# Graph network on one core: own rows and leaky ReLU of two dense layers taken from TensorE and ScalarE to VectorE

### What does this kernel compute?

```python
x = _layernorm(x + _L0_gnn_ref(...))   # two GCN convolutions
x = _layernorm(x + _L1_gnn_ref(...))   # attention
x = _layernorm(x + _L2_gnn_ref(...))   # relations
x = _layernorm(x + _L3_gnn_ref(...))   # messages and update

# relations, h_nb from the edges; without edges h_nb is 0
out = leaky_relu((nfeat + h_nb) @ res_fc_w.T, 0.01) + leaky_relu(nfeat * h_nb @ res_fc2_w.T, 0.01)
# update, aggregated from the edges; without edges it is 0
out = relu(concat([nodes, aggregated]) @ uW1 + ub1) @ uW2 + ub2
```

### What does the change do?

In the relation and update layers PE no longer adds the own rows. DVE adds them (`add_rows`): it reads the sum from PSUM and the loaded rows and writes `n_total` to SBUF, which ACT's squares and DVE's scaling then read in place of PSUM. In the relation layer ACT copies the projection out of PSUM (`n_plain`), DVE takes the leaky ReLU (`leak`), and PE multiplies by the centring pair alone. The loaded rows' buffer is released by the addition as well as by the transpose.

```diff
-    slope_pair = sb(ctx, "slope_pair", [P, 2, D])
-    bent_pair = sb(ctx, "bent_pair", [P, 2, D])
...
     def load(self, sp, n):
+        if self.added_rows:
+            if n >= AHEAD:
+                sp.wait_ge(self.added[n - AHEAD], self.added.done(n - AHEAD))
...
     def sum_up(self, pe, n):
+        elif self.layer == "relations":
+            pe.wait_ge(self.leaked[n], self.leaked.done(n))
         else:
             pe.wait_ge(self.bent[n], self.bent.done(n))
-        if not self.gcn:
+        if self.added_rows:
+            if n >= 2:
+                pe.wait_ge(self.added[n - 2], self.added.done(n - 2))
+        elif not self.gcn:
...
-                    nc.tensor.matmul(to[:, pair(q)], rows_s[:, pair(q)], slope_pair[:, :, :].rearrange("k j d -> k (j d)"),
-                                     start=(q == 0), stop=False, skip_group_check=True)
-                    last = nc.tensor.matmul(to[:, pair(q)], hidden[:, pair(q)], bent_pair[:, :, :].rearrange("k j d -> k (j d)"),
-                                            start=False, stop=True, skip_group_check=True)
+                    last = nc.tensor.matmul(to[:, pair(q)], hidden[:, pair(q)], cen_pair[:, :, 0:D],
+                                            start=(q == 0), stop=True, skip_group_check=True)
                     continue
-                nc.tensor.matmul(to[:, pair(q)], rows_s[:, pair(q)], cen_pair[:, :, 0:D], start=False, stop=False,
-                                 skip_group_check=True)
...
     def bend(self, act, n):
-            nc.scalar.activation(self.hidden[:, n % 2, :], self.hidden_t[:, :], ACT.Relu).then_inc(self.bent[n], 1)
+            nc.scalar.activation(self.plain[:, n % 2, :], self.hidden_t[:, :], ACT.Copy).then_inc(self.bent[n], 1)
 
     def squares(self, act, n):
+        if self.added_rows:
+            act.wait_ge(self.added[n], self.added.done(n))
+            nc.scalar.activation(self.square[:, n % 2], self.total[:, n % 2], ACT.Square, scale=0.125).then_inc(self.squared[n], 1)
+            return
...
+    def leak(self, dve, n):
+        dve.wait_ge(self.bent[n], self.bent.done(n))
+        if n >= 2:
+            dve.wait_ge(self.summed[n - 2], self.summed.done(n - 2))
+        nc.vector.scalar_tensor_tensor(out=self.hidden[:, n % 2, :], in0=self.plain[:, n % 2, :], scalar=SLOPE,
+                                       in1=self.plain[:, n % 2, :], op0=ALU.mult, op1=ALU.max).then_inc(self.leaked[n], 1)
+
+    def add_rows(self, dve, n):
+        dve.wait_ge(self.summed[n], self.summed.done(n))
...
+        nc.vector.tensor_tensor(self.total[:, n % 2].rearrange("p j d -> p (j d)"), self.sum_t[n % 2][:, :],
+                                self.rows[:, n % AHEAD].rearrange("p j d -> p (j d)"), ALU.add).then_inc(self.added[n], 1)
...
     def scale_rows(self, dve, n):
+        if self.added_rows:
+            nc.vector.tensor_tensor(self.res[:, n % 4], self.total[:, n % 2], over_width(self.scale[:, n % 2], P, ROWS, D),
+                                    ALU.mult).then_inc(self.ready[n], 1)
+            return
...
 # relation stage, DVE's order
-                    over_turns((powers_nodes, 2, BLOCKS), (scale_conv, 3, BLOCKS), (add_terms, 3, BLOCKS), (invert_nodes, 2, BLOCKS),
-                               (scale_nodes, 2, BLOCKS), (sum_up, 1, BLOCKS), (scale, 0, BLOCKS))
+                    over_turns((add_nodes, 2, BLOCKS), (scale_conv, 3, BLOCKS), (powers_nodes, 2, BLOCKS), (add_terms, 3, BLOCKS), (sum_up, 1, BLOCKS),
+                               (leak_nodes, 1, BLOCKS), (invert_nodes, 2, BLOCKS), (scale_nodes, 2, BLOCKS), (scale, 0, BLOCKS))
 # update stage, DVE's order
-                    over_turns((powers_nodes, 2, BLOCKS), (powers, 2, BLOCKS), (ease, 2, BLOCKS), (invert_nodes, 2, BLOCKS),
+                    over_turns((add_nodes, 2, BLOCKS), (powers_nodes, 2, BLOCKS), (powers, 2, BLOCKS), (ease, 2, BLOCKS), (invert_nodes, 2, BLOCKS),
```

More of the change, by code:

```diff
@@ L295, in build @@
         rest9 = sb(c, "rest9", [9, 2, 513])
-        slope = sb(c, "slope", [P, D])
-        slope_mean = sb(c, "slope_mean", [P, 2])
         pick9 = sb(c, "pick9", [9, 3])
@@ L519, in _ @@
                 settle()
[L520 to L523, removed]
                 vec.tensor_scalar(bent2[:, :], cen2[:, 0:D], 1.0 - SLOPE, None, ALU.mult).then_inc(*v.one())
[L525 to L534, removed]
                 vec.tensor_copy(m_w2t[:, :], made_t[1][0:D, 128:256]).then_inc(*v.one())
@@ L690, in __init__ @@
             self.gcn, self.mlp = gcn, mlp
+            self.added_rows = layer in ("relations", "update")
             self.out_width = W1 if gcn else D
@@ L706, in __init__ @@
                 self.hidden = sb(c, "n_hidden", [P, 2, 512])
+                self.plain = sb(c, "n_plain", [P, 2, 512])
+                self.leaked = sig.get("n_leaked")
+            if self.added_rows:
+                self.total = sb(c, "n_total", [P, 2, ROWS, D])
+                self.added = sig.get("n_added")
             if gcn:
@@ L844, in copy @@
             act.wait_ge(self.turned[n], self.turned.done(n))
-            if n >= 4:
-                act.wait_ge(self.summed[n - 4], self.summed.done(n - 4))
+            if self.layer == "relations":
+                if n >= 4:
+                    act.wait_ge(self.projected[n - 4], self.projected.done(n - 4))
+            else:
+                if n >= 4:
+                    act.wait_ge(self.summed[n - 4], self.summed.done(n - 4))
             nc.scalar.activation(self.turned_s[:, n % 4, :], self.turned_t[:, :], ACT.Copy).then_inc(self.copied[n], 1)
@@ L859, in bend @@
                     act.wait_ge(self.convolved[n - 2], self.convolved.done(n - 2))
+            elif self.layer == "relations":
+                if n >= 2:
+                    act.wait_ge(self.leaked[n - 2], self.leaked.done(n - 2))
             else:
@@ L866, in bend @@
             else:
-                nc.scalar.activation(self.hidden[:, n % 2, :], self.hidden_t[:, :], ACT.Relu).then_inc(self.bent[n], 1)
+                nc.scalar.activation(self.plain[:, n % 2, :], self.hidden_t[:, :], ACT.Copy).then_inc(self.bent[n], 1)
         def squares(self, act, n):
-            act.wait_ge(self.summed[n], self.summed.done(n))
             if n >= 2:
                 act.wait_ge(self.powered[n - 2], self.powered.done(n - 2))
+            if self.added_rows:
+                act.wait_ge(self.added[n], self.added.done(n))
+                nc.scalar.activation(self.square[:, n % 2], self.total[:, n % 2], ACT.Square, scale=0.125).then_inc(self.squared[n], 1)
+                return
+            act.wait_ge(self.summed[n], self.summed.done(n))
             nc.scalar.activation(self.square[:, n % 2].rearrange("p (g j) d -> p g j d", g=2), self.sums(n)[:, :, :, 0:D], ACT.Square,
@@ L894, in copy_conv @@
                                   ).then_inc(self.conv_copied[n], 1)
+        def leak(self, dve, n):
+            dve.wait_ge(self.bent[n], self.bent.done(n))
+            if n >= 2:
+                dve.wait_ge(self.summed[n - 2], self.summed.done(n - 2))
[3 more added lines that the diff above has]
+            dve.wait_ge(self.summed[n], self.summed.done(n))
+            if n >= 2:
+                dve.wait_ge(self.ready[n - 2], self.ready.done(n - 2))
+            if n >= 2:
+                dve.wait_ge(self.squared[n - 2], self.squared.done(n - 2))
+            nc.vector.tensor_tensor(self.total[:, n % 2].rearrange("p j d -> p (j d)"), self.sum_t[n % 2][:, :],
+                                    self.rows[:, n % AHEAD].rearrange("p j d -> p (j d)"), ALU.add).then_inc(self.added[n], 1)
         def powers(self, dve, n):
@@ L1372, in add_terms, with leak_nodes, add_nodes @@
                         nc.vector.tensor_tensor(terms[:, n % 4], conv[:, n % 4], rooted[:, n % 4], ALU.add).then_inc(terms_made[n], 1)
+                    def leak_nodes(n):
+                        nodes.leak(dve, n)
+                    def add_nodes(n):
+                        nodes.add_rows(dve, n)
                     def powers_nodes(n):
```

### What did one profiled run look like?

The page is one execution under the profiler, slowest core; times in us unless marked ns, Lnnn a source line. Parts: engine busy times, 40 slices in busy tenths (PEclk is TensorE's granted clock), DMA queues, the critical chain, the costliest instruction groups (busy, mean ns, idle before and its releaser), DMA issues. The chain is left out here.

```text
span 6578.7 us, 79250 instructions
## 1 busy us (share of the span) xinstructions
PE 5458.9 (83%) x25043; PEld 3398.9 (52%) x25043; DVE 3310.7 (50%) x6337; ACT 1897.7 (29%) x3531; POOL 3026.5 (46%) x3149
## 2 busy tenths in 40 slices
PE   5998662999999995999778888888888886888887
PEld 3776441777677772566634444444444443444444
DVE  5554331666555554455556565555655553333332
ACT  2554331444333331211101222222222222222222
POOL 3776777666444445654031111111111101777777
PEclk9998775999999997555598888888888887888887
DMA  5997442888655553443122111122212101222221
GB/s 148 288 290 217 125 126 49 212 219 221 160 138 138 137 133 80 100 103 88 43 66 49 46 48 49 46 48 50 50 47 51 45 23 49 61 68 60 60 60 40
DMA packets 1169633, 662.85 MB, mean 101 GB/s; under 512 B 965594, under 2 KB 973386, under 8 KB 1169220
## 3 DMA queue, kind: packets, MB, share of 16 engines
q1 hardware_dynamic: 1068868, 568.72, 32.0%
q0 software_dynamic: 100352, 89.06, 7.0%
HBM read 397.49 MB, written 262.73 MB: 100 GB/s over the span
## 5 line engine op out<-in xcount | busy, mean ns | idle before, releaser
L2058 POOL DMA_INDIRECT r_got<-x_table,slot_idx x392 | 370.8, 946 | 1755.5 <-DVE r_rows L2248 1477.3
L2144 PE MATMUL r_proj_t<-r_masked,rel_pair 128*128 128x512 f32 x1960 | 869.9, 599 | 0.0
L2275 DVE SCALAR_TENSOR_TENSOR r_masked<-r_kind,r_both_t 128x512 f32<-128x512 int32 x980 | 656.4, 685 | 259.3 <-PE r_proj_t L2144 252.9
L1127 ACT ACTIVATE s_square<-s_sum_t 128x256 f32<-128x256 f32 x392 | 150.5, 384 | 1981.0 <-PE s_sum_t L2182 1257.4
L900 DVE TENSOR_REDUCE n_power<-n_square 128x8 f32<-128x512 f32 x392 | 268.9, 686 | 845.3 <-ACT n_square L873 845.3
L2144 PEld LDWEIGHTS r_proj_t<-r_masked,rel_pair 128*128 128x128 f32 x1960 | 372.2, 194 | 429.0 <-issue 400.5
L2350 POOL DMA_INDIRECT m_rows<-x_table,slot_idx x392 | 377.5, 963 | 443.7 <-POOLq L2048 324.5
L1410 POOL DMA_INDIRECT b_rows<-h_table,slot_idx x392 | 370.7, 946 | 410.1 <-PE b_rows_t L1453 286.1
L1852 POOL DMA_INDIRECT t_got<-x_table,slot_idx x392 | 376.8, 961 | 248.4 <-issue 107.3
L1229 POOL DMA_INDIRECT a_got<-node_table,src_idx x392 | 371.7, 948 | 191.0 <-issue 99.7
L1050 POOL DMA_INDIRECT node_table<-slot_info,put_slot x392 | 386.0, 985 | 154.5 <-issue 127.6
(11 more groups left out here) (357 smaller groups left out, 11752.3 us busy)
## 6 DMA issues: line engine op xcount, KB each, us to landing
n_rows<-x_table SPq DMA_DIRECT2D x294, 256.0 KB
x_table<-n_res SPq DMA_DIRECT2D x196, 256.0 KB
node_table<-n_wide SPq DMA_DIRECT2D x98, 272.0 KB, 3.8
x_table<-n_res SPq DMA_DIRECT2D x98, 260.0 KB
h_table<-n_conv SPq DMA_DIRECT2D x98, 256.0 KB
x_table<-s_res SPq DMA_DIRECT2D x196, 128.0 KB
n_rows<-in_x_dram SPq DMA_DIRECT2D x97, 256.0 KB
out_dram<-n_res SPq DMA_DIRECT2D x97, 256.0 KB
```

What stands on the lines that cost most here:

```text
L2058: nc.gpsimd.indirect_dma_start(out=got[:, n % RING, t, :], out_offset=None, in_=x2_table, in_offset=bass.IndirectOffsetOnAxis(ap=slot_idx[ ...
L2144: nc.tensor.matmul(proj_t[n % 2][:, :], rel_pair[:, r, :], masked[:, r, :], start=False, stop=(r == RELS - 1), skip_group_check=True).then ...
L2275: nc.vector.scalar_tensor_tensor(out=masked[:, r, :], in0=kind[:, n % 3, :], scalar=float(r), in1=both_t[:, :], op0=ALU.is_equal, op1=ALU. ...
```

### How fast was the old version?

| | |
|---|---|
| median of 3 runs | 6569.19 us (6562.54 to 6571.18) |
| the profiled execution | 6580.47 us |
| its span | 6578.7 us |
| mean granted TensorE clock | 0.84 |
| PE busy | 5458.9 us (83%) |
| DVE busy | 3310.7 us (50%) |
| ACT busy | 1897.7 us (29%) |
| relation stage (its sums on PE, L831 and L833), turns counted at | 1140 to 1725 us of the span |
| update stage (its sums on PE, L836 and L839), turns counted at | 1733 to 2497 us of the span |

### Did it help?

Change in run time: +3.0%.

| | before | after |
|---|---|---|
| median of 8 runs each | 6570.67 us (6561.35 to 6580.16) | 6766.16 us (6747.54 to 6776.76) |
| ratio | | 1.030, 95% interval 1.0287 to 1.0313 |
| span of the profiled execution | 6578.7 us | 6767.1 us |
| mean granted TensorE clock | 0.84 | 0.785 |
| first to last product of the relation stage's sums | 1146.0 to 1709.8: 563.8 us | 1141.3 to 1675.0: 533.7 us |

The change costs 3%. The relation stage is 30 us shorter, the update stage 234 us longer. The other stages moved little: from the last product of the update stage to the end it was 4082 us and is 4072 us.

What follows compares the result with a forecast made beforehand. PE was taken to bound both stages, with DVE becoming the relation stage's bound after the change. Savings of 20 us (relation) and 69 us (update) gave 6569 - 89 = 6480 us, range 6430 to 6550 in 8 of 10 cases.

Steps and rivals of the forecast that it cites:

- The relation stage: Relation layer's stage: DVE becomes the bound at about 5.6 us a turn, 0.2 us saved 98 times, 20 us.
- The step that failed: Update layer's stage: PE keeps the bound and saves 0.7 us a turn, 98 times, 69 us.
- The size of the removed work: Both stages: eight PE instructions fewer a turn, four pairs, worth about 0.9 us a turn in either.
- The route to a slower time: Both stages: PE waiting for DVE, clock about 0.75, 70 us lost in relation, update gain eaten; about 6600 us; slower 0.15.
- wait for ACT's squares: Relation stage: DVE waits inside a turn from its addition through ACT's squares to its reduction; 0.4 us left uncovered.
- The prices of DVE: DVE's addition in both stages and leaky ReLU in one: 0.65 us each, from a 691 ns scaling, some overlap.
- The 0.2 us a turn taken off: Update stage: 0.2 us of the 0.9 us lost to the addition ahead of ACT's squares and the next bend.

### Why was the prediction wrong?

**The forecast** was 6480 us, within 6430 to 6550: 20 us saved in the relation stage and 69 us in the update stage, both from 6569 us. Measured were 6766.16 us, against 6570.67 us before. The relation stage came out near its forecast; the update stage took 234 us more.

**The main cause.** The change made the kernel slower because, with eight fewer instructions a turn, TensorE lost its full clock for the whole update stage. The granted clock there fell from 0.97 to 0.56, that is, half rate nearly all the time, and the stage went from 763 to 997 us although PE had less to do. Shown by taking product and addition apart: with the removed instructions put back, multiplying the rows by zeros, and DVE's addition kept, the stage took 766 us at a clock of 0.95; with neither the product on PE nor the addition on DVE it took 991 us at 0.56. With work of the same amount at another place of the turn it took 805 us at 0.92.

**The step that failed** is the one for the update stage: "PE keeps the bound. Of 0.9 us I take off 0.2 us", 0.7 us saved in each of 98 turns. PE did keep the bound, but all that it still had to do was priced at the clock of the kernel before. The forecast was 69 us saved; 234 us were lost. The sixteen 64-column products of a turn, which nobody touched, take 3.67 us in the kernel after where the granted clock is 0.50 (2222.01 to 2225.62 us) and 2.00 us where it is 1.00 for a moment (2233.11 to 2235.04 us).

The size of the removed work was right. In the trace of before the sums of a turn in the update stage run from the first to the second of these lines (start, length):

```profile
2103.50 0.49 PE L836 MATMUL n_sum_t<-cen_pair,n_turned_s 128*128 128x128 f32 x2
...
2106.33 0.20 PE L1464 MATMUL s_sum_t<-split,b_root 9*128 9x65 bf16 x1
```

That is 2.83 us at a clock of 1.00. In the kernel after, in the turn with the full clock, they run from 2233.11 to 2235.04 us, 1.93 us. The difference is the 0.9 us of the forecast, and it was lost many times over by the clock.

**The route to a slower time** was named, with about 6600 us: PE, made to wait for DVE, would see its clock fall to about 0.75 in the relation stage, and a like drop would eat the gain of the update stage. Its outcome was right in kind, and its cause was not. No wait for DVE was there in the update stage: PE is recorded busy 250.00 of 250 us, and leaving the addition out changed the stage by 7 us. It also placed the danger in the relation stage, where PE does idle after the change (busy 188 of 200 us) and its clock stayed at 1.00. So idle time of PE, seen as a busy share, did not tell which stage would lose its clock; a stage without any did. The sum of that route was also too low by its own terms: 70 us lost in the relation stage alone make about 6640 us, and the update stage's 7.76 us less 0.9, divided by 0.75, are 9.1 us a turn, which is not a gain eaten but some 135 us more lost.

**The relation stage** was forecast well: DVE becomes its bound, at about 5.6 us a turn instead of 5.78, for 20 us. Of the 5.6 us, 5.15 were to be DVE's work and 0.4 its wait for ACT's squares. The timeline of DVE after the change shows a turn from one addition to the next (start, length):

```profile
1499.63 0.69 DVE L913 TENSOR_TENSOR n_total<-n_sum_t,n_rows 128x512 f32<-128x512 f32 x1
1500.47 0.43 DVE L1388 TENSOR_TENSOR a_conv<-a_conv_t,inv_last 128x256 f32<-128x256 f32 x1
1501.07 0.69 DVE L920 TENSOR_REDUCE n_power<-n_square 128x8 f32<-128x512 f32 x1 [0.18 <-ACT n_square L873]
1501.68 0.42 DVE L1396 TENSOR_TENSOR a_terms<-a_conv,a_rooted 128x256 f32<-128x256 f32 x1
1502.01 1.27 DVE L1381 TENSOR_TENSOR_SCAN a_scan<-a_same,a_scan,a_rows_t 128x512 f32<-128x512 bf16 x1
1503.20 0.67 DVE L903 SCALAR_TENSOR_TENSOR n_hidden<-n_plain 128x512 f32<-128x512 f32 x1
1503.78 0.19 DVE L926 RECIPROCAL n_scale<-n_deviation 128x8 f32<-128x8 f32 x1
...
1505.12 0.69 DVE L913 TENSOR_TENSOR n_total<-n_sum_t,n_rows 128x512 f32<-128x512 f32 x1
```

The turn is 5.49 us (1505.12 less 1499.63). DVE is busy for 186.52 of 200 us there, which makes 5.12 us of work and 0.37 us idle in a turn; 0.18 us of that is the wait for ACT's squares beyond the short operation put in between. PE now waits for the leaky ReLU in each turn, 30.2 us in 91 turns. The stage became 30 us shorter in the traces; changed alone, the relation layer saved 21 us of the median (ratio 0.9974, interval 0.9962 to 0.9987).

**The prices of DVE** held. In the stretch 1160 to 1660 us of the kernel after (line, busy, mean ns):

```profile
L934 DVE TENSOR_TENSOR n_res<-n_total,n_scale 128x512 f32<-128x512 f32 x91 | 63.0, 692 | 3.1
L913 DVE TENSOR_TENSOR n_total<-n_sum_t,n_rows 128x512 f32<-128x512 f32 x91 | 62.9, 691 | 0.0
...
L903 DVE SCALAR_TENSOR_TENSOR n_hidden<-n_plain 128x512 f32<-128x512 f32 x91 | 60.6, 666 | 0.0
```

The scaling takes 692 ns from SBUF, as it took 691 ns from PSUM, and the two new operations 691 and 666 ns. The forecast counted 1.3 us a turn for these two, overlap taken off; DVE's work in the relation stage rose from 3.85 to 5.12 us a turn, by 1.27 us. The 0.2 us a turn taken off in the update stage for the addition ahead of ACT's squares was too much: with the product in place the stage took 766.2 us with the addition and 764.7 us without. These 1.5 us are no more than what separates two kernels with the same update stage (763.1 us before the change, 764.7 us with the relation layer alone changed), and PE's wait for ACT's bend was not longer for the addition: 18.9 us with it and 19.9 us without, between 1740 and 2420 us.

**What stays open.** Which property of PE's work decides on the clock was not isolated. With four of the eight instructions put back against zeros the stage held 0.92 and was the shortest of all, 741 us (one run); with all eight instructions' worth of work ahead of the projection it held 0.91 but took 805 us (one run). So some of the work is needed, and its amount alone does not settle the time; how much the place counts is not shown by one run. Nor is it shown why the relation stage, which lost eight instructions a turn as well, kept 1.00. Products of another width, and other places, were not tried.

### What carries over to other kernels?

Where a stage is bound by TensorE, taking products away can cost its clock, and with it more than the products: here eight of 49 instructions a turn were worth the difference between 763 and 997 us. Before pricing such a removal, look at the granted clock in short windows: before the change the update stage had windows of six microseconds at 0.83, with PE busy throughout, under a mean of 0.96, and it lost the clock; the relation stage showed 1.00 over 540 us, and it kept it. Two stages make this a hint and not a rule. Where the clock falls, test it by putting the work back against zeros: if both the clock and the time come back, as 0.95 and 766 us did here, the missing work is the cause. Half of that filler may then do as well as all of it (741 us, in one run).

### What did the runs show of the hardware?

- PE can run at half clock for most of 1000 us while its record shows no idle time: in the kernel after the change it is busy 950.00 of 950 us at a granted clock of 0.56, between 1740 and 2690 us.
- Products with a block of zeros held the clock as products with data did: 0.95 with them, 0.96 with the centring matrix in their place, in the same stage.
- The loss was not in proportion to the work taken away: over like stretches of the update stage the granted clock is 0.95 with the eight removed instructions put back against zeros, 0.92 with four of them (one run), and 0.56 with none.
- After the change the relation stage, in which PE is busy 188 of 200 us with a wait in every turn, kept 1.00, and the update stage, in which it is busy 250 of 250 us, had 0.56; so the busy share of the record does not tell which level is granted.
